# Cross attention on eight cores: turned probabilities through DRAM, square root and reciprocal in the layer norm, sums in three banks, new orders

### What does this kernel compute?

```python
def _L0_xattn_ref(left, right, Wq, Wk, Wv):          # left (4, 1024, 256), right (4, 154, 256)
    q, k, v = left @ Wq, right @ Wk, right @ Wv
    attn = softmax(q @ k.T * 256 ** -0.5)
    return attn @ v + left

def _L1_xattn_ref(Q, K, V, W_Q, W_K, W_V, W_O, ln_gamma, ln_beta):   # Q from above, K = V = context
    Qh, Kh, Vh = 16 heads of 64 of Q @ W_Q, K @ W_K, V @ W_V
    scores = Qh @ Kh.T / 8 + causal mask (-1e9 above the diagonal)
    ctx = softmax(scores) @ Vh, heads joined
    x = Q + ctx @ W_O
    mu, var = mean and variance of x over its 256 columns
    return (x - mu) * rsqrt(var + 1e-5) * ln_gamma + ln_beta
```

### What was edited?

It does four things. First, all four groups now turn their probabilities with the block transposes and DMA. Each step's transposed tile goes as one transfer to a tensor in DRAM (`put`, 16 of them, 640 contiguous bytes a piece), out of four slots of one step each; a group comes back in four transfers, one for each 32 partitions (`fetch`, pieces of 2,560 bytes; the last group in two halves of two tiles, four transfers each, pieces of 1,280 bytes). The `turn` items of TensorE and their copies out of PSUM are gone. Second, the inverse standard deviation is a square root on ScalarE, whose first use is a dummy one, and a reciprocal on VectorE, in place of an addition and a power on GpSimd. Third, the sums take three banks: tiles 0 and 1 share one, tiles 2 and 3 have one each. Fourth, the order of every engine and the users of the banks are new throughout; of these the diff shows the ends.

```diff
@@ -31,9 +31,10 @@
 MASKED = -1.0e9
 WARM = 7
 RING = 3
-SHUFFLED = 3
+SLOTS = 4
+SHUFFLED = 4
 RANGES = (((0, NT),), ((0, NT),), ((0, NT),), ((0, 2), (2, NT)))
-SUMS = ((0, 1), (2, 3))
+SUMS = ((0, 1), (2,), (3,))
 
 PACKED = (("first", KD * D + KD * JZ), ("wq0", KD * D), ("x0", KD * N // 2), ("x1", KD * N // 2), ("wv0", KD * D),
           ("wk0h", KD * HALF), ("wq0h", KD * HALF), ("wk1h", KD * HALF), ("wv0h", KD * HALF), ("wv1h", KD * HALF),
...
-        scores 15 0, project 1 1, project 1 2, scores 15 1, attend 1 0, turn 12, turn 13, turn 14, project 3 3,
-        project 3 2, project 3 0, project 2 2, project 2 0, project 2 3, turn 15, attend 3 0, attend 3 1,
-        attend 2 0, project 3 1, project 7 0, project 2 1, project 6 1, project 7 1, project 4 1, project 5 0,
-        project 6 0, project 4 0, project 5 1, project 4 2, project 5 3, project 7 2, project 7 3, project 5 2,
-        project 6 2, project 4 3, project 6 3""",
...
+        scores 11 0, scores 12 0, scores 12 1, scores 13 0, scores 13 1, scores 14 1, scores 14 0, attend 0 0,
+        attend 1 0, keep 1, keep 0, scores 15 0, scores 15 1, project 2 2, keep 2, project 0 0, project 0 3,
+        project 2 0, project 3 1, project 3 0, project 1 0, project 2 1, project 1 1, project 1 2, project 1 3,
+        project 3 3, project 2 3, project 0 1, attend 2 0, attend 3 0, project 5 0, project 5 1, project 4 1,
+        project 7 1, project 7 0, project 6 0, project 6 1, project 4 0, project 4 3, attend 3 1, project 5 3,
+        project 0 2, project 7 3, project 6 3, project 4 2, project 3 2, project 7 2, project 5 2, project 6 2""",
...
+        shuffle 11, inverse 13, max 14 0, max 14 1, shuffle 12, shuffle 13, inverse 14, attend_lo 0 0 0,
+        attend_lo 1 0 0, max 15 0, max 15 1, attend_lo 1 0 1, attend_lo 0 0 1, inverse 15, shuffle 14,
+        shuffle 15, wo_lo 3, wo_lo 2, attend_lo 2 0 1, attend_lo 2 0 0, attend_lo 3 0 1, attend_lo 3 0 0,
+        moments 0, moments 1, centre 0, rstd 0, centre 1, rstd 1, result 0, attend_lo 3 1 1, attend_lo 3 1 0,
+        result 1, moments 3, centre 3, rstd 3, result 3, moments 2, centre 2, rstd 2, result 2""",
...
     "sync": """
-        move 0, move 1, move 2, store 0, store 1, store 2, store 3""",
+        put 0, put 1, put 2, put 3, fetch 0 0, put 4, put 5, put 6, put 7, fetch 1 0, put 8, put 9, put 10,
+        put 11, put 12, put 13, fetch 2 0, fetch 3 0, put 14, put 15, fetch 3 1, store 0, store 3, store 1,
+        store 2""",
 }
 
...
-        blocks = sb("blocks", [P, 2, BLOCKS, NT, HG + 1, TR])
-        early = blocks[:, :].rearrange("p g b t h n -> p (g b t h n)")
+        blocks = sb("blocks", [P, SLOTS, BLOCKS, HG + 1, TR])
+        early = blocks[:, :].rearrange("p s b h n -> p (s b h n)")
 
...
+        passage = [nc.dram_tensor(f"passage{g}", (BLOCKS, P, NT, (HG + 1) * TR), F32, kind="Internal").ap()
+                   for g in range(SHUFFLED)]
+
...
-            def move(g):
-
-                for t in range(NT):
-                    sp.wait_ge(*done("shuffle", g * NT + t))
+            def put(s):
+
+                g, t = divmod(s, NT)
+                sp.wait_ge(*done("shuffle", s))
+                sp.dma_start(passage[g][:, :, t, :].rearrange("b p f -> p b f"),
+                             blocks[:, s % SLOTS].rearrange("p b h n -> p b (h n)")).then_inc(passed[s % SLOTS], 16)
+
+            def fetch(g, r):
+
+                tiles = range_tiles(g, r)
                 for item in readers_before(g):
                     sp.wait_ge(*done(*item))
-                for a in range(BLOCKS):
-                    for b in range(BLOCKS):
-                        sp.dma_start(pt[b * TR:(b + 1) * TR, g % 2, a], blocks[a * TR:(a + 1) * TR, g % 2, b])\
-                          .then_inc(moved[g], 16)
+                for s in range(g * NT + tiles.start, g * NT + tiles.stop):
+                    sp.wait_ge(passed[s % SLOTS], 16 * (s // SLOTS + 1))
+                for b in range(BLOCKS):
+                    sp.dma_start(pt[b * TR:(b + 1) * TR, g % 2, :, tiles].rearrange("p a t h n -> p a t (h n)"),
+                                 passage[g][b, :, tiles].rearrange("(a p) t f -> p a t f", a=BLOCKS))                      .then_inc(moved[g][r], 16)
 
...
-            def inverse_deviation(t):
-
-                pool.wait_ge(*done("moments", t))
-                pool.tensor_scalar(var_eps[:, t:t + 1], mean_var[:, t, 1:2], EPS, None, ALU.add).then_inc(var_ready, 1)
-                pool.wait_ge(var_ready, done("rstd", t)[1])
-                pool.tensor_tensor(rstd[:, t:t + 1], var_eps[:, t:t + 1], minus_half[:, :], ALU.pow)\
-                    .then_inc(made["rstd"], 1)
 
...
+            def root_table():
+
+                act.activation(spread[:, 0:1], eps[:, :], ACT.Sqrt).then_inc(made["root_table"], 1)
+
+            def deviation(t):
+                act.wait_ge(*done("moments", t))
+                act.wait_ge(*done("root_table"))
+                act.activation(spread[:, t:t + 1], mean_var[:, t, 1:2], ACT.Sqrt, bias=eps[:, :])\
+                    .then_inc(made["deviation"], 1)
+
...
             def shuffle(s):
                 g, t = divmod(s, NT)
                 dve.wait_ge(*done("norm", s))
-                if t == 0 and g >= 2:
-
-                    dve.wait_ge(moved[g - 2], 16 * BLOCKS * BLOCKS)
-                elif s < RING:
+                if s >= SLOTS:
+
+                    dve.wait_ge(passed[s % SLOTS], 16 * (s // SLOTS))
+                if s < RING:
                     dve.wait_ge(probs_blank, RING)
-                dve.transpose(blocks[:, g % 2, :, t].rearrange("p b h n -> p h b n"),
+                dve.transpose(blocks[:, s % SLOTS].rearrange("p b h n -> p h b n"),
                               probs[:, s % RING, :].rearrange("p (h b n) -> p h b n", h=HG + 1, b=BLOCKS))\
                    .then_inc(made["shuffle"], 1)
 
...
+            def inverse_deviation(t):
+                dve.wait_ge(*done("deviation", t))
+                dve.reciprocal(rstd[:, t:t + 1], spread[:, t:t + 1]).then_inc(made["rstd"], 1)
+
...
                 if g < SHUFFLED:
-                    pe.wait_ge(moved[g], 16 * BLOCKS * BLOCKS)
+                    pe.wait_ge(moved[g][r], 16 * BLOCKS)
                 else:
                     pe.wait_ge(*done("tail_out", g, r))
```

More of the change, by code:

```diff
@@ L43 @@
     "tensor": """
[L44 to L48, removed]
@@ L49 @@
-        scores 9 0, queries 6, values 1, queries 7, scores 9 1, scores 10 0, scores 11 0, scores 10 1,
-        scores 11 1, scores 12 0, attend 0 0, keep 0, keep 1, scores 12 1, project 0 3, project 0 2,
-        project 0 1, scores 13 0, project 1 3, scores 14 0, scores 13 1, project 1 0, scores 14 1, project 0 0,
-        scores 15 0, project 1 1, project 1 2, scores 15 1, attend 1 0, turn 12, turn 13, turn 14, project 3 3,
-        project 3 2, project 3 0, project 2 2, project 2 0, project 2 3, turn 15, attend 3 0, attend 3 1,
@@ L54 @@
-        attend 2 0, project 3 1, project 7 0, project 2 1, project 6 1, project 7 1, project 4 1, project 5 0,
-        project 6 0, project 4 0, project 5 1, project 4 2, project 5 3, project 7 2, project 7 3, project 5 2,
-        project 6 2, project 4 3, project 6 3""",
-    "scalar": """
[L58 to L66, removed]
@@ L67 @@
-    "vector": """
[L68 to L83, removed]
@@ new lines @@
+        warm, keys0 0, keys0 1, mix 0, mix 1, scores0 0, scores0 1, scores0 3, scores0 2, values0_tail,
+        values0_main, turn0 0, turn0 1, turn0 2, turn0 3, keys 0, keys 1, y 0, y 1, keys 2, queries 1,
+        queries 0, scores 0 1, queries 2, scores 0 0, scores 1 0, scores 2 0, scores 1 1, queries 3, scores 2 1,
+        scores 3 0, scores 4 0, scores 3 1, scores 4 1, scores 5 1, scores 5 0, scores 6 1, queries 5,
+        queries 4, scores 6 0, values 1, scores 7 1, scores 7 0, scores 8 0, scores 9 0, scores 8 1, keys 3,
@@ new lines @@
+        queries 6, scores 9 1, scores 10 0, queries 7, scores 10 1, scores 11 1, values_tail, values 0,
+        scores 11 0, scores 12 0, scores 12 1, scores 13 0, scores 13 1, scores 14 1, scores 14 0, attend 0 0,
+        attend 1 0, keep 1, keep 0, scores 15 0, scores 15 1, project 2 2, keep 2, project 0 0, project 0 3,
+        project 2 0, project 3 1, project 3 0, project 1 0, project 2 1, project 1 1, project 1 2, project 1 3,
+        project 3 3, project 2 3, project 0 1, attend 2 0, attend 3 0, project 5 0, project 5 1, project 4 1,
@@ new lines @@
+        project 7 1, project 7 0, project 6 0, project 6 1, project 4 0, project 4 3, attend 3 1, project 5 3,
+        project 0 2, project 7 3, project 6 3, project 4 2, project 3 2, project 7 2, project 5 2, project 6 2""",
+    "scalar": """
+        keys0_out 0, keys0_out 1, mix_out 1, exp0 1, exp0 0, exp0 3, exp0 2, values0_tail_hi, values0_main_hi,
+        turn0_tail_hi, turn0_main_hi, wq_hi 1, turn0_tail_again, keys_hi 1, keys_hi 0, y_hi 0, y_hi 1,
```

(70 more changed lines are left out.)

### What does the profiler show before the change?

One profiled execution on the slowest core, in us unless ns is written; L12 is line 12 of the kernel. 1 busy time (PEld: TensorE's weight loads), 2 busy tenths in 40 slices (PEclk: granted clock), 3 DMA queues, 4 the chain that ended last, 5 costly groups with the idle time before them and its releaser, 6 DMA issues.

```text
span 86.2 us, 1660 instructions; the slowest of 8 cores (82.4 to 86.2 us)
## 1 busy us (share of the span) xinstructions
PE 77.2 (90%) x482; PEld 58.2 (68%) x482; DVE 58.5 (68%) x141; ACT 48.5 (56%) x182; POOL 40.6 (47%) x61
## 2 busy tenths in 40 slices
PE   5999999999899999999999999955999999999400
PEld 5996959798589987469588269941259742699300
DVE  1001584999999989999998999980019514436990
ACT  6012457978549999999897992888042005500000
POOL 4980005541070897479997976488006000004370
PEclk9999999999999999999999999999569999999995
DMA  0999999899940000146355555454554300000033
GB/s 0 307 155 299 312 274 327 295 327 344 116 40 6 0 4 0 37 119 148 84 122 126 132 122 142 120 122 118 124 139 118 76 0 0 8 0 0 22 107 122
DMA packets 5194, 10.59 MB, mean 123 GB/s; under 512 B 1088, under 2 KB 1984, under 8 KB 5184
## 3 DMA queue, kind: packets, MB, share of 16 engines
q1 hardware_dynamic: 5184, 10.47, 46.4%
HBM read 6.01 MB, written 0.52 MB: 76 GB/s over the span
## 4 chain that ended last, share of the span: by engine, by line
PE 41%; SPq 22%; DVE 17%; issue 7%; DMA 4%; POOL 4%; POOLq 1%; ACT 1%; DVEq 0%
SPq L319 22%; PE bank L1042 8%; DMA pt<-blocks 4%; PE bank L852 4%; PE bank L1034 4%; PE bank L839 3%; DVE keys_lo L665 3%; PE bank L895 3%; POOL probs L357 3%; PE bank L1055 2%; PE bank L1008 2%; PE bank L1059 2%; PE bank L1057 2%; PE bank L870 2%; DVE neg_max L697 2%
## 5 line engine op out<-in xcount | busy, mean ns | idle before, releaser
L357 POOL TENSOR_TENSOR probs<-exps,inv_sums 128x512 f32<-128x512 f32 (+1 forms) x32 | 22.1, 718 | 12.4 <-DVE inv_sums L704 12.3
L503 ACT ACTIVATE exps<-bank,neg_max 128x154 f32<-128x154 f32 x64 | 24.4, 415 | 3.2 <-DVE neg_max L697 3.0
L503 ACT ACTIVATION_READ_ACCUMULATOR exps<-bank,neg_max 128x1 f32 x64 | 14.8, 232 | 0.0
L697 DVE TENSOR_REDUCE neg_max<-bank 128x2 f32<-128x308 f32 x32 | 13.8, 460 | 0.2
L579 DVE TENSOR_TENSOR cT_lo<-bank,cT_hi 128x512 fp32r<-128x512 f32 (+1 forms) x10 | 5.5, 580 | 9.7 <-ACT cT_hi L421 9.6
L421 ACT ACTIVATE cT_hi<-bank 128x512 fp32r<-128x512 f32 (+1 forms) x10 | 4.5, 521 | 10.6 <-PE bank L1042 10.6
L995 PE MATMUL bank<-keys_hi,qT_hi 128*128 128x308 f32 x32 | 10.0, 313 | 0.1
L999 PE MATMUL bank<-keys_hi,qT_lo 128*128 128x308 f32 x32 | 9.8, 306 | 0.3 <-DVE qT_lo L579 0.3
L997 PE MATMUL bank<-keys_lo,qT_hi 128*128 128x308 f32 x32 | 9.8, 307 | 0.0
L714 DVE STREAM_TRANSPOSE blocks<-probs 128x640 f32<-128x640 f32 x12 | 9.6, 822 | 0.2 <-POOL probs L357 0.2
L1042 PE MATMUL bank<-pt,v_main 128*64 128x512 f32 (+1 forms) x40 | 9.5, 601 | 0.0
(11 more groups left out here) (102 smaller groups left out, 161.2 us busy)
## 6 DMA issues: line engine op xcount, KB each, us to landing
pt<-blocks SPq DMA_DIRECT2D x48, 80.0 KB, 2.1
pt<-packed_dram SPq DMA_DIRECT2D x4, 512.0 KB, 11.5
wq_raw<-packed_dram SPq DMA_DIRECT2D x2, 512.0 KB, 11.7
wo_raw<-packed_dram SPq DMA_DIRECT2D x2, 512.0 KB, 15.3
blocks<-packed_dram SPq DMA_DIRECT2D x2, 256.0 KB, 5.6
x_cols<-packed_dram SPq DMA_DIRECT2D x2, 256.0 KB, 6.0
out_dram<-yT SPq DMA_DIRECT2D x4, 128.0 KB, 2.0
first<-packed_dram SPq DMA_DIRECT2D x1, 416.0 KB, 3.6
```

The source lines that it names most:

```text
L357: last = pool.tensor_tensor(dst, exps[:, s % RING, :, start:start + width], inv_sums[:, t, :].unsqueeze(2).broadcast_to([P, HG, width]), A ...
L503: last = act.activation(exps[:, s % RING, h, :], bank_of("scores", s, pair)[:, a * J:(a + 1) * J], ACT.Exp, bias=neg_max[:, t, h:h + 1], a ...
L697: dve.tensor_reduce(neg_max[:, t, 2 * pair:2 * pair + 2], two, AX.X, ALU.max, negate=True)\
```

### What were the times without the change?

| | |
|---|---|
| time, median of 3 runs | 88.17 us (87.46 to 89.41) |
| profiled execution, its own time | 88.05 us |
| its span on the slowest core (core 4) | 86.2 us |
| spans of the eight cores | 82.4 to 86.2 us |
| busy PE, PEld, DVE, ACT, POOL | 77.2, 58.2, 58.5, 48.5, 40.6 us |
| chain that ended last | PE 41%, SPq 22%, DVE 17%, issue 7%, DMA 4%, POOL 4% |
| DMA | 10.59 MB, mean 123 GB/s |

### Faster or slower?

New time over old: 1.144, so slower.

| | before | after |
|---|---|---|
| time, median | 88.79 us (87.46 to 89.93, 4 runs) | 100.69 us (99.97 to 102.04, 4 runs) |
| span of the slowest core | 86.2 us | 98.8 us |
| busy PE, DVE, ACT, POOL | 77.2, 58.5, 48.5, 40.6 us | 79.1, 58.9, 49.8, 36.7 us |
| DMA | 10.59 MB, mean 123 GB/s | 17.13 MB, mean 173 GB/s |

The kernel became slower: ratio 1.144, 95% interval 1.125 to 1.162.

What follows compares the result with a forecast made beforehand. It took SyncE's one-by-one issue of small transfers as the bound where the change acts. TensorE 1.3 us earlier, 1 us in the norm and a little from the orders made 2.5 us, or 85.7 us, range 83.0 to 90.0.

Steps and rivals of the forecast that it cites:

- group 1 "should be back by about 53 us": SyncE's 36 issues instead of 48 bring group 1 earlier, removing some 2 us of waiting and 1.5 us of slow clock.
- a group's fetch 4 us: On the DMA ports, a group's return from DRAM was estimated at 4 us, based on stores of 1 KB pieces.
- A put was given 1.3 us: On the DMA ports, one put was estimated at 1.3 us, from 1 KB stores at 115 GB/s and share 0.34.
- the work of the DMA engines: Puts and fetches together were to need about 36 us in a stretch of 41, so the ports should hold.
- The rival: 640-byte puts load the engines, queues back up, groups 2 and 3 come late, TensorE idles: 91 us; slower by over 2%: 0.20.
- The 20 transposes: On TensorE, these transposes and their copies go, saving another 2 us.
- The last shuffle: At the end: shuffle at 62 us, last put near 69, last fetch near 74, TensorE ending near 80 instead of 81.
- The norm: Behind the last matmul, a two-step power of two tiles becomes a short root and a reciprocal of one: 1 us gained.

### Why was the prediction wrong?

**The main cause.** The prediction said 85.7 us; it took 100.69 us. The way through DRAM sends each group's 1.3 MB through the DMA engines twice, on one queue, with a fetch that runs at only about 217 GB/s. So the groups came later than with the old moves, and TensorE stood still for over 10 us and fell to half clock. With the same orders, issues and waits and a quarter of that traffic the kernel took 81.67 us, 0.940 of the time before (0.934 to 0.946). The kernel before with nothing changed but the way of three groups, now through DRAM, took 1.069 of its time (1.052 to 1.085).

**The step that failed: group 1 "should be back by about 53 us".** It came at 64.06 us, against 59.08 us before. For this step the prediction counted only issues: 36 in place of 48, and SyncE did stop being the limit. It named no time for the puts and the fetch of this group to land. A put landed in 7.9 us in the median and a fetch transfer of 320 KB in 6.6 us; with the traffic cut to a quarter, as many transfers of 80 KB needed 1.7 and 2.5 us. In the chain of waits the last put of group 1 was issued from 44.7 us on, behind the fetch of group 0, and landed at 54.0 us. Its own fetch then took from 54.12 to 64.02 us, on a queue that had run empty.

The Trainium skill, "DMA: Bandwidth & Descriptors", section "Queues, rings and completion order", says that each DMA engine takes the descriptors of one queue in ring order, though a later one may finish its write before an earlier one. The trace fits that, though it does not tell which transfer a byte belongs to: behind the issue of the fetch of group 0 the engines first moved about its 1.3 MB, at 170 GB/s up to 49 us, and then about the 1.3 MB of the puts, at 256 GB/s.

**The term that was mis-sized.** The prediction gave a group's fetch 4 us. At the 217 GB/s at which it ran with full engines that is 6.0 us, and from the first issue to the landing it was 9.9 us, since it also began slowly (55 GB/s in its first two microseconds of traffic). The estimate took its rate from 1 KB stores out of 128 partitions. A nearer row was there in the profile of before, the old moves, with pieces of 2,560 bytes into 32 partitions as well (us; PE, PEld, DVE, ACT, POOL busy; clock, DMA share, GB/s):

```profile
45.00:55.00 10.00, 9.91 (x69) 7.45 (x70) 9.64 (x24) 7.51 (x35) 6.93 (x10) 1.00 0.53 127
```

That is 240 GB/s at full share and 5.5 us for a group. A put was given 1.3 us, which is more than the store rate makes of its 328 KB (1.0 us) and than the 0.9 us that it takes at the measured 358 GB/s.

**The check that should have caught it.** The prediction added up the work of the DMA engines, about 36 us (its terms make 36.8), and found room in a stretch of 41 us. The engines then worked 43.5 us at full share between the first put and the last fetch, more than that stretch. And even a sum that fits is no proof that each transfer is on time: the puts of a group, its fetch and the puts of the next stand in line, and every one of them has an engine waiting, TensorE 13.5 us for fetches, VectorE 10.0 us for a slot, SyncE 17.0 us for puts to land.

**The rival.** The prediction's way to a slower kernel (queues back up, groups come late, half clock, 91 us) was the one that came true, but for another reason than it gave, and with 100.69 us it went much further. It feared the 640-byte pieces of the puts. They ran at up to 358 GB/s. With three quarters of the put bytes left out the kernel took 91.33 us, 1.048 of the time before, with about as many fetch bytes left out 84.60 us, 0.970 of it: the fetches are the dearer half, but the puts cost too.

**Why the fetches are slow, as far as it was settled.** With the same bytes and pieces written to all 128 partitions instead of 32, the time was 96.32 us against 87.49 us for the kernel before. The quotient is 1.10 in place of 1.134 by medians, without an interval. The queue's work fell from 67.4 to 58.4 us, and single microseconds, in part perhaps those of puts, moved 338 and 387 GB/s. The Trainium skill, "SBUF — State Buffer", section "Door 1: The DMA port swizzle", gives 189 GB/s for transfers of 1 MiB into partitions 0 to 31, with about 218 GB/s as their limit, and 328 GB/s into all 128, since 32 partitions cover half of the ports. The 217 GB/s here are near that limit, and the rise agrees in direction. That run gives back a quarter to a third of the loss. How the rest divides between the bytes, the slow start of a fetch, and the order on the one queue stays open: a second queue for the puts was not tried, nor fewer cores at a time.

**TensorE, and the last group.** The 20 transposes did go, but TensorE's busy time rose from 77.2 to 79.1 us, since two stretches ran at the lower clock (eight main matmuls took 2.74 and 3.61 us, 1.87 us at full clock). The last shuffle was put at 62 us, the last put at 69 us and the last fetch near 74 us. The last shuffle ended at 74.8 us, since the scores of the last step stood on TensorE behind the late attention of group 1, and its put landed at 83.0 us. With light traffic that shuffle ended at 61.3 us, so this step went wrong with group 1; the 7 us between that shuffle and its landing, where the queue was counted, were near the 8.2 us measured. Moving those scores ahead of the attention of group 1 gave 99.81 us, a ratio of 1.142: nothing, because the last puts then waited behind the fetches instead. Letting fetches go without waiting for puts to land gave 97.85 us, a ratio of 1.134, not told apart either. So neither the order nor the two waits in series was the cause by itself.

**What was right.** Group 1 held up the kernel before because SyncE issued its small transfers one by one, 0.59 us each. The norm was worth what was said, 1 us: from the first statistics behind the last matmul to the end it was 5.1 us before, and 3.9 us from the last statistics after (4.0 us in the kernel with light traffic). And the changed kernel with its traffic made light is 6% faster than before, more than the 2.5 us that the prediction gave the whole change. How much of that is due to the orders, the norm and the third bank, and how much to a way that was lighter than the old moves, was not taken apart. The heavy traffic used up all of that and 12 us more.

### What carries over to other kernels?

A transfer that replaces many small ones is priced by its own full time to landing and by what stands ahead of it in its queue, not by its issue: write the chain of put, fetch and next put down with a rate for each, and see when each consumer gets its data. A sum of DMA work that fits into a stretch does not show that. Take the rate from a row with the same destination partitions and piece size, and test such a change first with its bytes cut and all waits kept: here that told in one run that the bytes cost the time and not the structure.

### What did the runs show of the hardware?

Pieces of 640 bytes written from 128 partitions to DRAM moved 324 to 358 GB/s in the windows above, faster than pieces of 2,560 bytes read back into 32 partitions (205 to 233 GB/s), with the DMA engines about equally full. A fetch on a queue that had run empty moved 55 GB/s in its first two microseconds of traffic and 217 GB/s in the six behind them. The issue of a put of 512 pieces took SyncE 0.43 us in the median, less than that of an old move of 32 pieces (0.59 us). TensorE was at 1.2 GHz from 58 to 67 us, after it had been idle since 53.7 us, and back at 2.4 GHz from 68 us on, after it had worked again since 64.06 us.
